# Two state tiles scanned in one run of 512 columns in a state-space block with a fixed-point loop

**Profiler page.** One profiled execution on the slowest core, in us unless ns is written; L12 is line 12 of the kernel. 1 busy time (PEld: TensorE's weight loads), 2 busy tenths in 40 slices (PEclk: granted clock), 3 DMA queues, 4 the chain that ended last, 5 costly groups with the idle time before them and its releaser, 6 DMA issues.

```text
span 2169.0 us, 46361 instructions
## 1 busy us (share of the span) xinstructions
PE 1669.6 (77%) x13626; PEld 1168.6 (54%) x13626; DVE 1949.6 (90%) x3701; ACT 1581.6 (73%) x4190; POOL 1593.1 (73%) x1293
## 2 busy tenths in 40 slices
PE   3877787777877877777878777777777778767985
PEld 2655555554555555554555555555555555545774
DVE  3899999998899999998999999998999999996465
ACT  3887777876877778777877877877878778763354
POOL 0788888874788788874778788875788888782574
PEclk7999999998999999998999999999999999997998
DMA  5000000000000000000000000000000000004013
GB/s 50 1 1 0 0 0 0 0 0 1 1 0 0 0 0 0 0 0 1 2 0 0 0 0 0 0 0 0 2 0 0 0 0 0 0 11 154 24 51 91
DMA packets 58450, 21.25 MB, mean 10 GB/s; under 512 B 38934, under 2 KB 54956, under 8 KB 58380
## 3 DMA queue, kind: packets, MB, share of 16 engines
q1 hardware_dynamic: 55628, 14.74, 3.1%
q0 software_dynamic: 2752, 5.64, 1.0%
HBM read 15.46 MB, written 4.92 MB: 9 GB/s over the span
## 4 chain that ended last, share of the span: by engine, by line
PE 32%; DVE 20%; issue 18%; POOL 14%; ACT 11%; DVEq 2%; SPq 2%; DMA 1%; POOLq 0%; ACTq 0%
PE ups L1318 12%; DVE hring L896 12%; POOL gring L384 10%; PE yps L1297 6%; PE mm L1261 5%; ACT U L471 5%; ACT nrm L533 3%; PE mm L1256 2%; PE mm L1330 2%; DVE U L947 2%; SPq L301 2%; DVEq L896 2%; DVE xD L832 1%; POOL y_rows L432 1%; ACT nmr L530 1%
## 5 line engine op out<-in xcount | busy, mean ns | idle before, releaser
L384 POOL TENSOR_TENSOR gring<-hring,crep 128x1024 f32<-128x1024 f32 x576 | 1362.4, 2365 | 353.2 <-DVE hring L896 289.3
L896 DVE TENSOR_TENSOR_SCAN hring<-decay,hcar,ups 128x256 f32<-128x256 f32 x2304 | 1531.0, 725 | 38.7 <-PE ups L1318 29.4
L471 ACT ACTIVATE U<-v,Bn 128x256 f32<-128x256 f32 x2176 | 895.9, 498 | 0.0
L1318 PE MATMUL ups<-ident,U 128*128 128x128 f32 x4608 | 642.5, 280 | 11.4 <-ACT U L471 7.3
L1318 PEld LDWEIGHTS ups<-ident,U 128*128 128x128 f32 x4608 | 506.1, 142 | 211.4 <-issue 179.4
L1297 PE MATMUL yps<-gring,sel 128*32 128x256 f32 x4608 | 372.4, 393 | 253.4 <-POOL gring L384 253.4
L1297 PEld LDWEIGHTS yps<-gring,sel 128*32 128x32 f32 x4608 | 91.6, 108 | 390.1 <-POOL gring L384 336.3
L487 ACT ACTIVATE Bn<-bcs,rn 128x16 f32<-128x16 f32 x144 | 36.4, 300 | 139.2 <-DVE rn L823 139.2
L1261 PE MATMUL mm<-imix,yT 128*128 128x256 f32 x544 | 134.2, 389 | 0.0
L1277 PE MATMUL mm<-ident,cexp 128*128 128x128 f32 x576 | 79.8, 283 | 57.8 <-DVE xD L832 33.6
L196 POOL TENSOR_TENSOR U<-v,Bn 128x1024 f32<-128x1024 f32 x16 | 39.4, 2491 | 114.8 <-DVE v L828 114.8
(11 more groups left out here) (235 smaller groups left out, 1986.6 us busy)
## 6 DMA issues: line engine op xcount, KB each, us to landing
decay<-in_We SPq DMA_DIRECT2D x12, 384.0 KB, 6.9
decay<-in_We SPq DMA_DIRECT2D x12, 192.0 KB, 6.7
gring<-y_rows SPq DMA_DIRECT2D x8, 256.0 KB, 4.9
xmid<-in_hidden SPq DMA_DIRECT2D x8, 128.0 KB, 3.3
h_rows<-U SPq DMA_DIRECT2D x4, 256.0 KB, 2.3
out<-xmid SPq DMA_DIRECT2D x8, 128.0 KB, 1.9
U<-h_rows,nx POOLq DMA_INDIRECT x43, 2.6
y_rows<-U,nx POOLq DMA_INDIRECT x43, 2.3
```

Of the source, the lines that this page charges most:

```text
L384: nc.gpsimd.tensor_tensor(gring[:, g % 4, :, :], hring[:, g % 4, :, :], crep[:, b, q:q + 1, :].to_broadcast([128, 4, T]), ALU.mult).then_i ...
L471: last = A(U[:, q, tt, :, 32 * n:32 * n + 32], v[:, b, tt, :].rearrange("p (k d) -> p k d", k=8), ACT.Copy, scale=Bn[:, b, tt, 4 * q + n:4 ...
L896: last = V.tensor_tensor_scan(hring[:, g % 4, j, :], decay[:, tile, b, :], ups[:, (2 * g + k) % 4, (j % 2) * T:(j % 2 + 1) * T], car(tile, ...
L1318: last = TR(ups[:, (2 * g + k) % 4, (j % 2) * T + 128 * tt:(j % 2) * T + 128 * tt + 128], U[:, q, tt, 4 * blk + j, :], ident[:, :])
```

**Old kernel.**

| what | value |
| --- | --- |
| time, median of 3 | 2170.97 us (2169.15 to 2172.26) |
| the profiled execution: time, span | 2170.93 us, 2169.0 us |
| busy in the span: DVE, ACT, POOL, PE | 1949.6, 1581.6, 1593.1, 1669.6 us |
| granted TensorE clock, mean | 0.968 |
| one step in the loop (its aggregates `mv` at 700.47 and at 725.03) | 24.56 us |
| copy of the last columns, POOL L387 | x576, mean 193 ns |
| chain that ended last, by engine | PE 32%, DVE 20%, issue 18%, POOL 14%, ACT 11% |

**Task.**

```python
def _selective_scan(u, delta, A, Bm, Cm, D):
    def step(h, inp):
        dt_t, u_t, b_t, c_t = inp
        h = jnp.exp(dt_t[:, :, None] * A) * h + (dt_t * u_t)[:, :, None] * b_t[:, None, :]
        y = jnp.einsum('bdn,bn->bd', h, c_t) + D * u_t
        return (h, y)
...
def fp_step(y_prev):
    x_tilde = (x - y_prev) @ W_mix.T + y_prev
    bc = _shift1(y_prev) @ W_bc.T
    Bt = bc_normalize(B0 + bc[..., :D_STATE])
    Ct = bc_normalize(C0 + bc[..., D_STATE:])
    y = _selective_scan(x_tilde, delta, A, Bt, Ct, D)
    return layer_norm(y)

y0 = jnp.zeros_like(x)
y_star = jax.lax.fori_loop(0, FP_ITERS, lambda i, y: y + STEP * (fp_step(y) - y), y0)
y_star = jax.lax.stop_gradient(y_star)
y = fp_step(y_star)
```

**Modification.** In a step other than the first of a chunk, two neighbouring tiles are scanned by one instruction over 512 columns. In chunk 0 this holds for 15 of the 16 pairs, in the others for pairs 0 to 3 and 12 to 15. `decay` is laid out anew so that the two tiles of a pair lie side by side, and the decay in the second tile's first column is set to zero, so that nothing of the first tile enters the second. In chunks 1 to 3 what the old state contributes to that column, `hcar` times the decay there, is formed once per chunk for all evaluations (`hca`), transposed and copied (`hcaT`), and added in each step to the input's first column in PSUM by a one-column product of TensorE per pair; in chunk 0 the old state is zero. The products for B and C (`mix_bc`) and the mixing product (`mix_y`), which stood together, are set at two places of TensorE's order, and `D_SUM` goes from tile 17 to 18. Some semaphores are merged.

```diff
--- before.py
+++ after.py
@@ -46,10 +46,12 @@
 
 
 
-P_BACK, P_FORTH, P_MIX, P_REP = ((1, 2), (3, 2), (4, 1), (7, 0))
+P_BACK, P_FORTH, P_BC, P_MIX, P_REP = ((1, 2), (3, 2), (4, 1), (5, 0), (7, 0))
 
 D_STATS, D_AGGR, D_NORM, D_UPDATE, D_COPY, D_SUM, D_INVERSE, D_INPUTS, D_DX = \
-    (7, 8, 9, 13, 16, 17, 20, 20, 23)
+    (7, 8, 9, 13, 16, 18, 20, 20, 23)
+PAIRS_0 = tuple(m for m in range(16) if m != 4)
+PAIRS = (0, 1, 2, 3, 12, 13, 14, 15)
 
 
 A_C, A_END, A_COPY, A_ROOT, A_NORM = (2, 4, 4, 5, 6)
@@ -111,10 +113,12 @@
         dlow = sb("dlow", [RK + 1, TOK])
         delta = sb("delta", [128, NTT, DI])
         xm = sb("xm", [128, NTT, XW])
-        decay = sb("decay", [128, NTILE, NB, T])
+        decay = sb("decay", [128, NTILE // 2, NB, 2, T])
         yT = sb("yT", [128, NB, 2, T + 1])
         ylast = sb("ylast", [128, EV + 1, NB, 2])
         hcar = sb("hcar", [128, EV, NB, NTILE])
+        hca = sb("hca", [128, 2, 4, EV, NB])
+        hcaT = sb("hcaT", [4 * EV * NB, 2, 128])
 
         v = sb("v", [128, NB, NT, DI])
         xD = sb("xD", [128, NB, NT, DI])
...
@@ -185,7 +189,11 @@
         got = [sem(f"got{k}") for k in range(RING)]
         put = [sem(f"put{k}") for k in range(RING)]
         y_in = [sem(f"y_in{c}") for c in range(NC)]
-        o_p = sem("o_p"); o_y = sem("o_y"); o_g = sem("o_g"); x_out = sem("x_out"); stored = sem("stored")
+        o_p = sem("o_p"); o_y = sem("o_y"); x_out = sem("x_out"); stored = sem("stored")
+
+        def states_before(c):
+
+            return 2 * c + 4 * max(c - 1, 0)
 
         def alone(eng):
 
...
@@ -482,6 +491,8 @@
                 A(ssf[:, :, :], ss[:, :, :], ACT.Relu, bias=-EPS * EPS).then_inc(bc_floor, 1)
                 act.wait_ge(bc_floor, vu + 1)
                 A(sdb[:, :, :], ssf[:, :, :], ACT.Sqrt, bias=EPS * EPS).then_inc(bc_sd, 1)
+                if between:
+                    between()
                 act.wait_ge(rn_ok, vu + 1)
                 for tt in range(NT):
                     last = A(Bn[:, b, tt, :], bcs[:, tt, 0, :], ACT.Copy, scale=rn[:, tt, 0:1])
...
@@ -512,7 +523,7 @@
                 src = ups[:, n, :] if n < 4 else mm[:, n % 2, :]
                 for q in ((0, 1) if n < 8 else (2, 3)):
                     tile = (2 * q + k // 4) * 4 + k % 4
-                    last = A(decay[:, tile, :, :].rearrange("p b t -> p (b t)"), src, ACT.Exp,
+                    last = A(decay[:, tile // 2, :, tile % 2, :], src.rearrange("p (b t) -> p b t", b=NB), ACT.Exp,
                              scale=Aneg[:, tile:tile + 1])
                 last.then_inc(decay_ok, 1)
 
@@ -636,7 +647,11 @@
                                  ACT.Copy, scale=Bn[:, 0, tt, 12 + n:13 + n])
                 last.then_inc(quarter, 4)
 
-                form(c * UC + 1, 1)
+                def carry_out():
+                    act.wait_ge(hca_T, c)
+                    A(hcaT[:, :, :].rearrange("p k m -> p (k m)"), mm[0:4 * EV * NB, 1, 64:320], ACT.Copy).then_inc(hca_ok, 1)
+
+                form(c * UC + 1, 1, carry_out if c else None)
                 with act.Fori(0, EV - 1) as i:
                     u = c * UC + i * 2
                     n = c * (UC - 2) + i * 2 + 1
@@ -876,7 +891,7 @@
                         (D_INVERSE, lambda: inverse(vu)), (D_INPUTS, lambda: v_mixed(vu, b, nth)),
                         (D_DX, lambda: xd_in(mixed_x, b))]
 
-            def scans(u, b, i, static, first=None, after=()):
+            def scans(u, b, i, static, first=None, after=(), pairs=()):
 
                 def car(t0, t1):
                     if static:
@@ -891,10 +906,21 @@
                         dve.wait_ge(u_ok, u * 16 + 2 * g + k + 1)
                         if k == 0 and not (first is not None and g < 4):
                             dve.wait_ge(carried, u * 8 + g - 3)
+                        if first is None and 2 * g + k in pairs:
+
+                            tile = 4 * g + 2 * k
+                            V.tensor_tensor_scan(
+                                hring[:, g % 4, 2 * k:2 * k + 2, :].rearrange("p j t -> p (j t)"),
+                                decay[:, tile // 2, b, :, :].rearrange("p j t -> p (j t)"), ups[:, (2 * g + k) % 4, :],
+                                car(tile, tile + 1), ALU.mult, ALU.add).then_inc(scanned, 1)
+                            for place, step in after:
+                                if place in (tile, tile + 1):
+                                    step()
+                            continue
                         for j in (2 * k, 2 * k + 1):
                             tile = 4 * g + j
                             last = V.tensor_tensor_scan(
-                                hring[:, g % 4, j, :], decay[:, tile, b, :],
+                                hring[:, g % 4, j, :], decay[:, tile // 2, b, j % 2, :],
                                 ups[:, (2 * g + k) % 4, (j % 2) * T:(j % 2 + 1) * T],
                                 car(tile, tile + 1), ALU.mult, ALU.add)
                             if j % 2:
@@ -993,22 +1019,48 @@
                     V.tensor_scalar(nrmx[:, k, :], xmid[:, c, k % NTT, :], mvf[:, k, 0:1], rsf[:, k:k + 1],
                                     ALU.subtract, ALU.mult).then_inc(f_n, 1)
 
+            def first_states(c):
+
+                dve.wait_ge(carried, c * UC * 8)
+                for b in range(NB):
+                    for x, m0 in enumerate((0, 12)):
+                        V.tensor_tensor(
+                            hca[:, x, :, 1 - b:EV, b],
+                            hcar[:, 1 - b:EV, b, 2 * m0:2 * m0 + 8].rearrange("p i (m k) -> p m i k", k=2)[:, :, :, 1],
+                            decay[:, m0:m0 + 4, b, 1, 0:1].to_broadcast([128, 4, EV - 1 + b]), ALU.mult).then_inc(hca_in, 1)
+
+            def restart(b, c):
+
+                every = decay[:, :, b, 1, 0:1] if c == 0 else                     decay[:, :, b, 1, 0:1].rearrange("p (x m) o -> p x (m o)", x=4)[:, 0:4:3, :]
+                V.memset(every, 0.0).then_inc(hca_in, 1)
+
             def chunk(c, more):
+                pairs = PAIRS if c else PAIRS_0
+
+                def states():
+                    dve.wait_ge(decay_ok, c * 16 + 16)
+                    if c:
+                        first_states(c)
+                        dve.wait_ge(hca_in, states_before(c) + 4)
+                    restart(1, c)
                 scans(c * UC, 0, 0, True, first=c * 16,
-                      after=mixed(c * UC + 1, 1, c * (UC - 1) + 1))
+                      after=mixed(c * UC + 1, 1, c * (UC - 1) + 1) + [(18, states)])
+                dve.wait_ge(scanned, c * UC * 16 + 16)
+                restart(0, c)
+                dve.wait_ge(hca_in, states_before(c + 1))
                 with dve.Fori(0, EV - 1) as i:
                     u = c * UC + i * 2
                     m = c * (UC - 1) + i * 2 + 1
 
-                    scans(u + 1, 1, i, False, after=chain(u, 0) + mixed(u + 2, 0, m + 1))
-                    scans(u + 2, 0, i + 1, False, after=chain(u + 1, 1) + mixed(u + 3, 1, m + 2))
+                    scans(u + 1, 1, i, False, after=chain(u, 0) + mixed(u + 2, 0, m + 1), pairs=pairs)
+                    scans(u + 2, 0, i + 1, False, after=chain(u + 1, 1) + mixed(u + 3, 1, m + 2), pairs=pairs)
                 w = c * UC + UC - 2
                 if more:
                     ln1_stats(c + 1, True)
                 after = chain(w, 0, last=True)
                 if more:
                     after = [(1, lambda: ln1_norm(c + 1, True)), (5, lambda: ln1_mod(c + 1))] + after
-                scans(w + 1, 1, EV - 1, True, after=after)
+                scans(w + 1, 1, EV - 1, True, after=after, pairs=pairs)
                 if more:
                     softplus(c + 1, 0, S_STATS)
                 stats(w + 1)
...
@@ -1249,13 +1301,16 @@
                     MM(mm[:, 0, tt * DI:(tt + 1) * DI], ident[:, :], xm[:, b * NT + tt, 0:DI], start=(tt == 0),
                        stop=False, skip_group_check=True)
 
-            def mix_y(vu, b):
+            def mix_bc(vu, b):
 
                 for tt in range(NT):
                     for k in range(2):
                         last = MM(mm[:, 1, 2 * NS * tt:2 * NS * (tt + 1)], yT[:, b, k, 128 * tt:128 * tt + 128],
                                   wbc[:, k, :], start=(tt == 0 and k == 0), stop=(k == 1), skip_group_check=True)
                 last.then_inc(bc_mm, 1)
+
+            def mix_y(vu, b):
+
                 for tt in range(NT):
                     for k in range(2):
                         last = MM(mm[:, 0, tt * DI:(tt + 1) * DI], yT[:, b, k, 1 + 128 * tt:129 + 128 * tt],
...
@@ -1298,7 +1354,7 @@
                               start=False, stop=(g // 2 == 3), skip_group_check=True)
                 last.then_inc(summed, 1)
 
-            def inputs(u, g, first=None, between=()):
+            def inputs(u, g, first=None, between=(), row=None):
 
                 q, blk = g // 2, g % 2
                 for k in range(2):
@@ -1315,8 +1371,16 @@
```

(71 more changed lines are left out.)

**Outcome.** Run time went down by 5.7%.

| kernel | median us | ratio to before, 95% interval |
| --- | --- | --- |
| before | 2170.76 (2169.15 to 2172.26) | |
| after | 2046.52 (2045.49 to 2047.11) | 0.9427 [0.9411, 0.9444] |

The change takes 124 us, 5.7%, nearly twice the 65 us that were forecast.

The account below looks back on a forecast made before the run. The prediction took VectorE to set the loop's pace. Merge 66 us plus waits 20, less 12 for GpSimd and added products and 9 for preparations, made 65 us saved: 2106 us, range 2055 to 2150.

Parts of the forecast that it names:

- VectorE sets the pace: In the loop VectorE was taken as the bound, busy 464.91 of 490 us, with idle time left on the other engines.
- The merge at 0.10 us a pair, 66 us: VectorE's scans: each merged pair saves 0.10 us, 17 steps at 1.5 us and 51 at 0.8 us, 66 us.
- The waits at 0.3 us a step, 20 us: VectorE's waits for squares (0.43 us) and inputs (0.27 us): the new order takes away 0.3 us in 68 steps, 20 us.
- The price of GpSimd's pace and the added products, 12 us: Slower GpSimd over merged groups and one-column products on TensorE ahead of the scans: 0.2 us a step given back, 12 us.
- The preparations at each chunk start, 9 us: First states, transposes and zeroing at each chunk: 3 us per chunk given back, 9 us.

**Why the prediction was wrong in its size.**

The forecast was 2106 us, 65 us less than before, in a range of 2055 to 2150 us. The kernel took 2046.5 us, 124 us less (ratio 0.9427 [0.9411, 0.9444]). The direction and the bound were right. Of the 59 us that the sum fell short, 40 are the gain from the waits, 12 a price for two other engines that wasn't there, 5 to 6 the preparations, and 1 the merge.

**Main cause of the gain.** VectorE bounds each step of the loop, and the change takes two things out of its sequence. Merging takes the fixed part of one scan out of each of 663 pairs: with everything else of the change in place, merging alone moved the time from 2113.4 to 2046.5 us, 67 us. The new order takes the waits between the copy of the B and C sums and the reciprocal of their norms out of each of 64 steps: put into the kernel before by itself, it gave 2109.9 us, 60 us less. The sum, 127 us, less about 3.5 us that the added preparations cost, is the 124 us. That these numbers close says nothing by itself, as they are differences of the same four medians. The traces check them by another way: 16 steps of chunk 0 are 2.56 us shorter each and 48 steps of the other chunks 1.81 us, 128 us together, and the merged pairs in the four last steps of the chunks should add 4. So about 8 us come back around the borders of the chunks; the preparations are 3 of them, and the rest was not traced.

The two parts are not independent. With the preparations the merge gave 49 us in the old order and 67 less 3.5 in the new one, 14 more. Of these, 8.5 are in chunk 0: there two tiles merge that had the copy and the sum of squares behind one each, so that no scan stands between the two any more, and in the old order the sum waits 0.86 us instead of 0.43.

**VectorE sets the pace: right.** A step in chunks 1 to 3 fell from 24.56 to 22.75 us, and that is what VectorE's own sequence lost: 0.84 us in the sixteen tiles that are scanned in eight instructions (10.31 to 9.47 us) and 0.98 us between copy and reciprocal (3.80 to 2.82 us). In 250 us inside the loop of the kernel after VectorE was busy 250.00 us, so within a step no other engine took anything back.

**The merge at 0.10 us a pair, 66 us: right.** The measured gain is 67 us. From the first start to the start of the next instruction, sixteen scans of 256 columns take 10.22 us (713.51 to 723.73) and eight of 512 take 9.39 us (776.10 to 785.49), so one starts every 0.639 us and every 1.174 us. That makes 2.09 ns a column and 0.104 us fixed. The size was in part luck. The forecast supposed that a scan costs two times the price per column of the elementwise products, and no row that it used showed that. Its own 0.9 to 1 ns, doubled, leave 0.13 to 0.18 us fixed; it wrote 0.11 to 0.16, and took 0.10 out of caution, below both. The Trainium skill (DVE: opcode table, instruction layouts, handler registers and perf-mode slots, section Datapath and trigger behaviour) says that the built-in scan runs at half throughput, since its result is fed back to an earlier stage. The Trainium skill (Vector Engine (DVE) Microarchitecture Reference, section Measured stream behaviour on trn2) gives 1.0417 ns a column for built-in operations; at half throughput that is an estimate of 2.08 ns for the scan, and this trace agrees with 2.09 ns. The same section of the Trainium skill adds about 75 ns fixed per instruction; here the measured 104 ns decides.

**The waits at 0.3 us a step, 20 us: the step that failed.** The forecast read two waits, 0.43 us for the squares and 0.27 us for the inputs of tile 20, and counted less than half of their sum, with no reason from the profile for the discount. Their removal gave 0.98 us a step, more than their sum of 0.70, and 60 us in all: this term was three times too small. The idle time in brackets doesn't hold all of a wait. Instructions that follow each other overlap at their seams: a single scan lasts 0.73 us, where in a row one starts every 0.64 us. A wait loses the overlap on both of its sides. At the wait for the squares the scan ahead runs out in full (0.09 us more), and the sum that follows is 0.20 us ahead of the next scan, where it is 0.11 without a wait. With the idle 0.43 us that makes about 0.6 us. The runs agree: with the mixing product moved behind the next inputs and the sum left at tile 17, so that this wait is the only one left, a step took 24.18 us, 0.60 more than with neither wait (23.58), and the wait for the inputs was worth the other 24.56 - 24.18 = 0.38 us, with 0.27 idle.

The two waits are also one chain and not two costs. With the sum moved to tile 18 alone the kernel took 2169.8 us, no change (ratio 1.0 [0.999, 1.0009]): the wait for the squares vanished and the one for the inputs grew from 0.27 to 0.88 us, since TensorE delivers those inputs only behind 1.81 us of mixing product, 8.32 us into the step in the kernel before as in this run. With the mixing product moved alone, behind the first inputs of the next group, it took 2145.6 us, 24 us less. Both together gave 60 us. What VectorE saves ahead of a later wait is lost to that wait until the later one is lifted.

**The price of GpSimd's pace and the added products, 12 us: absent.** The forecast took off 0.2 us a step for both. With the one-column products left out the kernel took 2044.6 us, within 2 us of the kernel with them and not distinguishable by the intervals. Their size was forecast well, 1 to 1.6 us of TensorE a step against 1.16 measured (busy 224.27 us of 250 with them, 211.57 without); what was wrong is that they would delay a scan. GpSimd is the slower one over the merged groups, as was forecast, but only by 0.10 us a group (a group every 2.45 us, since product and copy overlap, against VectorE's 2.35), and it has caught up and waits for VectorE, 0.58 us, at the next unmerged group. The slack stood in the profile before: GpSimd was idle 353 us before its products there, 289 of them until a scan of VectorE ended.

**The preparations at each chunk start, 9 us: too high.** All of the change but the merge took 2113.4 us where the new order alone took 2109.9 us, so states, transposes, copies and zeroing cost about 3.5 us, of which the traces show 3.0 us as a later start of the loop, 0.74 us in each of the four chunks.

**What to carry to other kernels.**

Where one engine sets the pace and is busy nearly all of a stretch (here 97%), each short wait in its sequence is worth its full length and the lost overlap on both of its sides. Count it in full, but first look for the next wait behind it, which may be fed by an engine that doesn't care when the first one ends. Merging two short instructions gains one fixed part, and the time from start to start of instructions in a row, not the duration of a single one, is the number to reckon with. Work added to another engine cost nothing here, as it fitted into time in which that engine waited. But a low share of busy time doesn't tell that alone: TensorE was busy 79% of the loop before, and still held VectorE up in each step by the order of its work. What decides is whether an instruction that the pacing engine waits for stands behind the added work.

**What the runs showed of the hardware.**

- The scan with its input in PSUM and its decay in SBUF costs 2.09 ns a column and 0.104 us fixed (from start to start 0.639 us for 256 columns, 1.174 us for 512), while elementwise instructions of 512 columns took 0.67 us.
- A product with one column and a weight block of 72 x 128 is recorded as two matmuls of 211 ns mean with weight loads of 193 ns mean, where a record of a transpose of 128 columns has 283 ns. Eight such products a step added 1.16 us to TensorE's busy time, 0.15 us each.
- A wait of 0.70 us in two pieces cost 0.98 us of VectorE's time: 0.60 us for a piece with 0.43 us idle, 0.38 us for one with 0.27 us.
